# Mixture-of-experts block on one core: first and last pair at fixed addresses, biases picked by a product, block turns in 64-column tiles, more warm products

## What was changed

The first pair is always block 0 with expert 0, and the last always block 7 with expert 7. Their W1 is now loaded at the start at fixed addresses, their W2 read from `w2_all`, and their rows read from `sxT` without `pair_sxT`; the register-driven loads run for pairs 1 to 13. The b1 of all pairs, once three VectorE operations over (pair, chunk, expert), is now a product of the transposed b1 with a one-hot matrix, copied by ScalarE. The counts of pairs and experts move ahead of the slot columns, and the three loads of block registers, once together after `share`, are made one at a time, the first two ahead of it. The turn of a block's rows, once one transpose of 128 columns, is two products with the identity on 64 columns each. `hidden(0)` comes ahead of the turn of block 1. Warm products: 4 to 17 after the queries, 2 to 3 after `attended(0)`, 4 to 10 and 4 to 5 around `bring_gates`. The semaphores of the weights become a ring of 8, and GpSimd splits b2 ahead of the second layernorm's rstd.

```diff
-    AHEAD = 6
+    AHEAD, WRING = 6, 8
     SXTS = 3
     HALF = P // 2
-    WARM, WARM_START = 4, 7
+    WARM, WARM_START = 17, 7
+    LAST = PAIRS - 1
     PARTS = 3
     TURNED = 2
     B2_ROWS = 96
+    B1_ROWS = E * FC
...
+
+
+            sp.dma_start(w1_sb[:, 0, :], w1[0:1, :, :].rearrange("o d f -> d (o f)")).then_inc(w1_fixed_in, 16)
+            sp.dma_start(w1_sb[:, LAST, :], w1[E - 1:E, :, :].rearrange("o d f -> d (o f)")).then_inc(w1_fixed_in, 16)
 
             for h in range(NH):
                 t = slice(h * TH, (h + 1) * TH)
...
             sp.wait_ge(expert_done, 1)
-            for i in range(PAIRS):
+            for i in range(1, LAST):
                 e = expert_of(sp, i)
 
-                if i == 2:
+                if i == 3:
                     sp.wait_ge(rows_in[0], 16)
                     sp.wait_ge(rows_in[1], 16)
                 if i >= AHEAD:
                     sp.wait_ge(h_ps, i - AHEAD + 1)
-                sp.dma_start(w1_sb[:, i, :], w1[bass.ds(e, 1), :, :].rearrange("o d f -> d (o f)")).then_inc(w1_in[i], 16)
+                sp.dma_start(w1_sb[:, i, :], w1[bass.ds(e, 1), :, :].rearrange("o d f -> d (o f)")).then_inc(w1_in[i % WRING], 16)
                 sp.dma_start(w2_sb[:, i, :, :], w2_all[:, bass.ds(e, 1), :, :].rearrange("p o c d -> p (o c) d"))\
-                    .then_inc(w2_in[i], 16)
+                    .then_inc(w2_in[i % WRING], 16)
 
...
             residual_base(1)
-            for h in range(NH):
-                rstd(h, mv2[:, h * TH:(h + 1) * TH, 1], rstd2[:, h * TH:(h + 1) * TH], mv2_done, eps2_done, rstd2_done)
-
-
+
+
+            pool.wait_ge(xb_done, NH)
             pool.wait_ge(b2_in, 16 * PARTS)
             pool.tensor_copy(b2_high[:], b2_sb[:]).then_inc(b2_high_done, 1)
             pool.wait_ge(b2_high_done, 1)
@@ -348,6 +357,9 @@
                 .then_inc(b2_parts_done, 1)
 
             pool.wait_ge(b2_parts_done, PARTS)
+            for h in range(NH):
+                rstd(h, mv2[:, h * TH:(h + 1) * TH, 1], rstd2[:, h * TH:(h + 1) * TH], mv2_done, eps2_done, rstd2_done)
+
...
             act.activation(wr_centred[:], ps[7][:, 0:E], ACT.Copy).then_inc(wrc_done, 1)
+            act.wait_ge(b1T_ps, 1)
+            act.activation(b1T[:], ps[7][0:B1_ROWS, P:2 * P], ACT.Copy).then_inc(b1T_done, 1)
             copy_xnt(0)
...
 
+            act.wait_ge(b1_ps, 1)
+            act.activation(pair_b1[:].rearrange("p i c -> p (i c)"), ps[4][:, 0:PAIRS * FC], ACT.Copy)\
+                .then_inc(pair_b1_done, 1)
...
             dve.tensor_scalar(b2_row_in[:], b2_row[:], 31, None, ALU.bitwise_and).then_inc(b2_row_done, 1)
+            dve.tensor_scalar(b1_row_of[:], b2_row[0:B1_ROWS, :], 2, None, ALU.logical_shift_right).then_inc(b1_row_done, 1)
             dve.tensor_scalar(block_start[:], block_at[:], BLOCK_ROUND, None, ALU.add).then_inc(block_start_made, 1)
             dve.scalar_tensor_tensor(pair_past[:], first_past[:], float(T), first_past[:], ALU.is_ge, ALU.add)\
                 .then_inc(past_made, 1)
             dve.wait_ge(b2_row_done, 1)
             dve.tensor_scalar(b2_expert[:], b2_row_in[:], 1.0, None, ALU.add).then_inc(b2_expert_made, 1)
+            dve.wait_ge(b1_row_done, 1)
+            dve.tensor_scalar(b1_expert[:], b1_row_of[:], 1.0, None, ALU.add).then_inc(b1_expert_made, 1)
 
...
 
             dve.wait_ge(rank_ps, 1)
             dve.tensor_tensor(placed[:], rank, onehot[:], ALU.mult).then_inc(placed_done, 1)
+            dve.wait_ge(past_made, 1)
+            dve.tensor_tensor(begun[:], pair_past[0:B2_ROWS, :, :],
+                              begin[0:B2_ROWS, :].unsqueeze(1).broadcast_to(pe_), ALU.is_gt).then_inc(begun_done, 1)
             dve.wait_ge(placed_done, 1)
             dve.reduce_sum(pos[:], placed[:], AX_X).then_inc(pos_done, 1)
+            dve.wait_ge(begun_done, 1)
+            dve.reduce_sum(begun_no[:], begun[:], AX_X).then_inc(begun_no_done, 1)
             dve.wait_ge(pos_done, 1)
 
             dve.tensor_scalar(start_of[:], pos[:], 0.5 - P / 2, BLOCK_ROUND, ALU.add, ALU.add).then_inc(start_of_done, 1)
+            dve.wait_ge(begun_no_done, 1)
+            dve.tensor_scalar(pair_expert[:], begun_no[0:1, :], 1.0, None, ALU.subtract).then_inc(expert_done, 1)
             dve.wait_ge(start_of_done, 1)
             dve.scalar_tensor_tensor(column[:], start_of[:], BLOCK_ROUND, pos[:], ALU.subtract, ALU.subtract)\
                 .then_inc(column_done, 1)
+
+            dve.scalar_tensor_tensor(pair_block[:], pair_no[0:1, :], 1.0, begun_no[0:1, :], ALU.add, ALU.subtract)\
+                .then_inc(block_done, 1)
             dve.wait_ge(block_start_made, 1)
             dve.tensor_tensor(in_block[:], block_start[:].unsqueeze(1).broadcast_to(tb),
                               start_of[:].unsqueeze(2).broadcast_to(tb), ALU.is_equal).then_inc(in_block_done, 1)
@@ -626,18 +659,17 @@
             for t in range(1, NT):
                 slot_column(t)
 
-            dve.wait_ge(past_made, 1)
-            dve.tensor_tensor(begun[:], pair_past[:], begin.unsqueeze(1).broadcast_to(pe_), ALU.is_gt)\
-                .then_inc(begun_done, 1)
+
+            pick = [B1_ROWS, PAIRS, FC]
+            dve.wait_ge(b1_expert_made, 1)
+            dve.wait_ge(chunk_made, 2)
+            dve.scalar_tensor_tensor(b1_pick[:], begun_no[0:B1_ROWS, :].unsqueeze(2).broadcast_to(pick), b1_expert[:],
+                                     b1_chunk[:].unsqueeze(1).broadcast_to(pick), ALU.is_equal, ALU.mult)\
+                .then_inc(b1_pick_done, 1)
             dve.wait_ge(order_ps, 1)
             dve.tensor_copy(order[:], ps[7][:, 0:NT]).then_inc(order_done, 1)
-            dve.wait_ge(begun_done, 1)
-            dve.reduce_sum(begun_no[:], begun[:], AX_X).then_inc(begun_no_done, 1)
-            dve.wait_ge(begun_no_done, 1)
-            dve.tensor_scalar(pair_expert[:], begun_no[0:1, :], 1.0, None, ALU.subtract).then_inc(expert_done, 1)
-
-            dve.scalar_tensor_tensor(pair_block[:], pair_no[0:1, :], 1.0, begun_no[0:1, :], ALU.add, ALU.subtract)\
-                .then_inc(block_done, 1)
+            dve.wait_ge(block_done, 1)
+            blocks = [0] + [block_of_pair(dve, i) for i in range(1, 2)]
 
 
...
                               in_block[:].unsqueeze(2).broadcast_to([P, NT, PARTS, NT]), ALU.mult)\
                 .then_inc(parts_in_done, 1)
 
-
-            dve.tensor_tensor(of_expert[:], begun_no[:].unsqueeze(2).broadcast_to(pe_),
-                              expert_no[:].unsqueeze(1).broadcast_to(pe_), ALU.is_equal).then_inc(of_expert_done, 1)
-            dve.wait_ge(of_expert_done, 1)
-            dve.tensor_tensor(b1_masked[:], of_expert[:].unsqueeze(2).broadcast_to([P, PAIRS, FC, E]),
-                              b1_sb.rearrange("p e c -> p c e").unsqueeze(1).broadcast_to([P, PAIRS, FC, E]),
-                              ALU.mult).then_inc(b1_masked_done, 1)
-            dve.wait_ge(b1_masked_done, 1)
-            dve.reduce_sum(pair_b1[:], b1_masked[:], AX_X).then_inc(pair_b1_done, 1)
+            blocks.append(block_of_pair(dve, 2))
             dve.wait_ge(gates_ps, 1)
             dve.reduce_sum(slot_gate[:], ps[5][:, 0:PARTS * NT].rearrange("p (k b) -> p b k", k=PARTS), AX_X).then_inc(slot_gate_done, 1)
             dve.wait_ge(slot_gate_done, 1)
@@ -693,33 +717,35 @@
                 dve.tensor_copy(sxT[:, b, :], ps[6 + b % 2][:, 0:P]).then_inc(sxT_done, 1)
 
             def place_sxt(i, b):
-                if i >= SXTS:
+                if i > SXTS:
                     dve.wait_ge(h_ps, i - SXTS + 1)
                 dve.wait_ge(sxT_done, min(i, NT - 1) + 1)
                 dve.tensor_copy(pair_sxT[:, i % SXTS, :], sxT[:, bass.ds(b, 1), :].rearrange("p o s -> p (o s)"))\
                     .then_inc(pair_sxT_done, 1)
 
             def residual(i, b):
-                here = acc[:, bass.ds(b, 1), 0:D].rearrange("p o d -> p (o d)")
+                at = slice(b, b + 1) if i in (0, LAST) else bass.ds(b, 1)
+                here = acc[:, at, 0:D].rearrange("p o d -> p (o d)")
                 if i:
                     dve.wait_ge(res_done, i)
                 dve.wait_ge(e_ps, i + 1)
                 dve.scalar_tensor_tensor(here, ps[HRING + i % ERING][:, 0:D], share[:, i:i + 1], here,
                                          ALU.mult, ALU.add).then_inc(res_done, 1)
...
 
-            dve.wait_ge(block_done, 1)
-            blocks = [block_of_pair(dve, i) for i in range(SXTS)]
-            for i in range(TURNED):
+            copy_sxt(0)
+            for i in range(1, TURNED):
                 copy_sxt(i)
                 place_sxt(i, blocks[i])
             dve.wait_ge(share_done, 1)
             for i in range(PAIRS):
                 if i + TURNED < NT:
                     copy_sxt(i + TURNED)
-                if i + TURNED < PAIRS:
+                if i + TURNED < LAST:
                     place_sxt(i + TURNED, blocks[i + TURNED])
-                if i + SXTS < PAIRS:
```

(77 more changed lines are left out.)

## The computation

```python
# attention: q from the normalised x, k and v from the context, per element
k, q = elu(ctx @ wk + bk) + 1, elu(layernorm(x) @ wq + bq) + 1
attn = q * (k / k_cumsum_over_heads) * v
x1 = x + tanh(g_xattn) * (attn @ wc + bc)
# experts: 8 of them, W1 128x512, W2 512x128
xn2 = layernorm(x1)
probs = softmax(xn2 @ Wr); e = argmax(probs); p_max = max(probs)
out = x1 + tanh(g_ffn) * p_max * (gelu(xn2 @ W1[e] + b1[e]) @ W2[e] + b2[e])
```

## The kernel as it stood

| | |
|---|---|
| time, median of 3 runs (lowest to highest) | 82.93 us (82.58 to 83.72) |
| the profiled execution: its own time, its span | 83.24 us, 81.4 us |
| busy PE / DVE / ACT / POOL | 62.4 / 43.2 / 33.4 / 32.1 us |
| DMA | 14.11 MB, mean 173 GB/s |
| longest shares of the chain that ended last | PE 48%, DVE 27%, DMA 6%, POOL 5% |
| in that chain by line | L883 19%, L899 16%, DVE reciprocal L495 8% |

### Profiler output for the unedited kernel

One profiled execution on the slowest core, in us unless ns is written; L12 is line 12 of the kernel. 1 busy time (PEld: TensorE's weight loads), 2 busy tenths in 40 slices (PEclk: granted clock), 3 DMA queues, 4 the chain that ended last, 5 costly groups with the idle time before them and its releaser, 6 DMA issues.

```text
span 81.4 us, 2031 instructions
## 1 busy us (share of the span) xinstructions
PE 62.4 (77%) x694; PEld 44.4 (55%) x694; DVE 43.2 (53%) x157; ACT 33.4 (41%) x91; POOL 32.1 (39%) x53
## 2 busy tenths in 40 slices
PE   4969998840699778655327999999999999998400
PEld 2235544210448453312007888888999999997300
DVE  5237899999987867999703023433324222232100
ACT  4324795750002259800000553444555666665000
POOL 6206896519001458238778400000000165544630
PEclk9999999999857999999555559999999999999996
DMA  0999999000005131605987989978867798401100
GB/s 16 276 304 307 291 291 240 1 0 0 0 0 137 39 94 57 198 3 153 246 323 249 309 277 354 337 279 256 302 240 246 267 242 267 177 32 36 60 32 0
DMA packets 13689, 14.11 MB, mean 173 GB/s; under 512 B 984, under 2 KB 9456, under 8 KB 13680
## 3 DMA queue, kind: packets, MB, share of 16 engines
q1 hardware_dynamic: 12896, 12.29, 49.1%
q0 software_dynamic: 640, 1.57, 6.8%
q10 hardware_dynamic: 144, 0.13, 0.8%
HBM read 8.49 MB, written 1.57 MB: 124 GB/s over the span
## 4 chain that ended last, share of the span: by engine, by line
PE 48%; DVE 27%; DMA 6%; POOL 5%; issue 4%; DVEq 3%; SPq 2%; ACT 1%; ACTq 0%
PE ps L883 19%; PE ps L899 16%; DVE inv L495 8%; DMA x_sb<-in_x_dram 6%; PE ps L804 3%; PE ps L728 3%; DVEq L230 2%; DVE xn L482 2%; DVE stats L461 2%; DVE kf L490 2%; POOL mv L282 2%; PE ps L733 2%; PE ps L893 2%; PE ps L862 2%; POOL rstd L282 1%
## 5 line engine op out<-in xcount | busy, mean ns | idle before, releaser
L439 ACT ACTIVATE hid<-ps,pair_b 128x128 f32<-128x128 f32 x60 | 17.2, 369 | 23.5 <-PE ps L883 23.5
L883 PE MATMUL ps<-pair_sxT,w_sb 128*64 128x128 f32 x240 | 17.2, 293 | 0.6 <-DVE pair_sxT L699 0.6
L361 POOL DMA_INDIRECT out_dram<-acc,order x8 | 7.8, 972 | 24.1 <-DVE acc L707 24.1
L899 PE MATMUL ps<-w_sb,hid 128*64 128x128 f32 x240 | 16.5, 282 | 0.3 <-ACT hid L439 0.3
L733 PE MATMUL ps<-ones 128*128 128x512 bf16 x38 | 12.0, 438 | 5.1 <-DVE inv L495 2.7
L883 PEld LDWEIGHTS ps<-pair_sxT,w_sb 128*64 128x64 f32 x240 | 15.0, 150 | 0.9 <-DVE pair_sxT L699 0.9
L707 DVE SCALAR_TENSOR_TENSOR acc<-ps,share,acc 128x128 f32 x15 | 5.3, 351 | 16.5 <-PE ps L899 16.5
L899 PEld LDWEIGHTS ps<-w_sb,hid 128*64 128x64 f32 x240 | 13.6, 142 | 0.5 <-ACT hid L439 0.5
L355 POOL DMA_INDIRECT acc<-x_rows,order x8 | 7.9, 990 | 5.1 <-DVE order L633 2.9
L733 PEld LDWEIGHTS ps<-ones 128*128 128x128 bf16 x38 | 3.4, 106 | 9.6 <-DVE inv L495 3.2
L693 DVE COPY sxT<-ps 128x128 f32<-128x128 f32 x8 | 2.3, 291 | 8.3 <-PE ps L728 5.8
(11 more groups left out here) (131 smaller groups left out, 86.5 us busy)
## 6 DMA issues: line engine op xcount, KB each, us to landing
w_sb<-in_w_dram SPq DMA_DIRECT2D x15, 256.0 KB, 4.3
w_sb<-w_all SPq DMA_DIRECT2D x15, 256.0 KB, 4.4
w_all<-in_w_dram SPq DMA_DIRECT2D x4, 512.0 KB, 7.2
c_sb<-in_ctx_dram SPq DMA_DIRECT2D x2, 256.0 KB, 4.1
x_sb<-in_x_dram SPq DMA_DIRECT2D x2, 256.0 KB, 4.5
x_rows<-x SPq DMA_DIRECT2D x2, 256.0 KB, 2.5
x_rows<-xn SPq DMA_DIRECT2D x2, 256.0 KB, 2.3
vcr_sb<-in_vcr_params_dram SPq DMA_DIRECT2D x1, 212.5 KB, 4.9
```

Source lines behind the costliest of these rows:

```text
L361: pool.indirect_dma_start(out=out_rows, out_offset=bass.IndirectOffsetOnAxis(ap=order[:, b:b + 1].bitcast(U32), axis=0), in_=acc[:, b, 0:D ...
L439: last = act.activation(hid[:, i % HIDS, c, :], ps[i % HRING][:, c * P:(c + 1) * P], ACT.Gelu, bias=pair_b1[:, i, c:c + 1])
L883: mm = pe.matmul(ps[i % HRING][j * HALF:(j + 1) * HALF, c * P:(c + 1) * P], w1_sb[:, i, c * P + j * HALF:c * P + (j + 1) * HALF], pair_sxT ...
L899: mm = pe.matmul(to[j * HALF:(j + 1) * HALF, 0:D], hid[:, i % HIDS, c, j * HALF:(j + 1) * HALF], w2_sb[:, i, c, :], start=False, stop=(c = ...
```

## On the chip

Change in run time: -5.1%.

The kernel after the change took 78.88 us (median of 4, 78.78 to 79.08) against 83.09 us for the kernel before in the same comparison (82.58 to 83.72): a ratio of 0.949, 95% interval 0.942 to 0.956. The profiled execution took 78.87 us with a span of 76.9 us, 4.5 us less than the span of before. From one execution of a kernel to another the granted TensorE clock can fall or stay, and the time moved by up to 3.8 us with it, so executions are given with their mean granted clock where that matters.

What follows compares the result with a forecast made beforehand. TensorE was taken to bound the kernel from about 43 us, a chain through VectorE, TensorE and gathered rows before. Gains 1.1 + 3.1 + 1.1 + 0.8 = 6.1 us, less 0.6, left 5.5: 77.4 us, range 75.6 to 79.9.

Steps and rivals of the forecast that it cites:

- The gain in the attention stage: First idle stretch of TensorE, attended(0): 1.5 us back from full clock, less 0.4 for warm products past the reciprocal: 1.1.
- the gain by the turns: Block turns with their b2 products: two 64-column products should cost about 0.22 us, giving 0.8 us over five turns.
- the deduction: 0.6 us taken off for counts now ahead of the order and weights of pairs 3 to 5 waiting for gathered rows.
- the main term: Start of the pairs: hidden(0) some 2 us earlier, hidden(1) ending near 43.9 instead of 46.97 us: 3.1 us.
- the bound named for it: At the start of the pairs, hidden(1) is bounded by block 1's gathered rows, there by 42.23 us at the latest.
- both stretches: Half clock in about 21 to 25 and 39 to 49 us, after TensorE idled; added warm products fill both idle stretches.
- The next result and hidden at full clock: Behind hidden(1), the following result and hidden run at full instead of half clock: 1.1 us.
- The way to slower that was named: Clock falls as TensorE awaits gathered rows; warm products around bring_gates and extra loads delay: near 85 us; slower, chance 0.04.

## Afterwards

### Why the prediction was right, and where its terms were off

The prediction was 77.4 us in a range of 75.6 to 79.9, as the sum of four gains and one deduction, 5.5 us in all. The measured time was 78.88 us, 4.2 us below 83.09. The direction held, and so did the main mechanism, an earlier start of the pairs at full clock. The gain in the attention stage was not there, the gain by the turns was mis-sized, the deduction was not needed, and the size of the main term was right though the bound named for it was not the one that held.

**The main cause.** The gain is the earlier start of the list of pairs at a clock that stays full. Hidden(0), the first step of the first pair, began at 40.59 instead of 43.29 us, 2.70 of the 4.46 us by which the last store came earlier. No single part that was put back alone carries it. With the order of hidden(0) alone put back the kernel took 77.97 us, with the register loads alone 78.99, with the weights' loads held back alone 79.12, all near the 78.88 of the full change; with these three and b1 on VectorE put back together it took 80.76 us and hidden(0) began at 43.31. Two chains lead to the first pairs, VectorE's (b1, register loads, first copy) and the DMA's (gathered rows beside weight loads). With all four parts put back both were late: VectorE's copy ended at 42.66 us and block 1's rows came at 42.83. That a cut in one chain is hidden by the other fits this, but it is argued and not shown: the run with the weights alone issued them later than before, behind block 1's gather. How the 2.7 us divide is open as well. With b1 and the register loads put back hidden(0) came 1.05 us later, counted from the first reciprocal. A part belongs to the fixed addresses, which no run undid: hidden(0) no longer waits for its rows to be placed, so it follows the start of VectorE's copy by 0.35 us (40.24 to 40.59) instead of 0.73 (42.56 to 43.29), with the placing in between:

```profile
42.56 0.30 DVE sxT L693
...
43.01 0.24 DVE pair_sxT L699
```

The ratio of the kernel with all four undone, 0.980 with an interval of 0.949 to 1.012, is a wide one.

**The clock.** The prediction took full clock in both stretches for what the added warm products buy. The clock did stay full (the mean rose from 0.907 to 0.987), but the warm products put alone into the old kernel brought it to 82.21 us, a ratio of 0.990. There TensorE stood idle for 2.34 us behind them with the late start of the pairs, and the clock fell all the same. With only the added ones around the gates taken away from the full change the kernel took 79.70 us, 0.8 more; but in its trace the clock fell before the missing ones could have run, so what they are worth is not shown, though its four executions had mean clocks of 0.927 to 0.952 and those of the full change 0.975 to 0.988. No run has the full change with none of the added ones. In that trace the clock was back 1.8 us behind the start of hidden(0) (half up to 42 us, 0.85 from 42 to 43, full behind 43); before, it stayed at half for 5.7 us behind it, to 49 us. The Trainium skill says in "TensorE: Matmul & The Clock Gate", Part 1, that "the default state is throttled, and activity releases the throttle". The traces agree in direction, with a delay both ways: before, TensorE was idle for 1.81 us up to 37.60, the granted clock fell to 0.50 (1.2 GHz) at about 39 us and stood there to 49 us, although TensorE was busy throughout from 44 us on, and it was 1.00 (2.4 GHz) again from 50 us on.

**The attention stage, predicted 1.1 us, measured nothing.** The forecast took 1.5 us back from the clock and 0.4 off for the overrun of the warm products. The product after the reciprocals did run at full clock, 1.05 us instead of 1.78. But 19 warm products in a row lasted 4.27 us, to 23.13, where its input was ready at 22.2, and the add behind it waits for VectorE's own queue as well: with 12 products in place of 17 TensorE began 1.0 us earlier and the second add came only 0.24 us earlier. The second add was at 26.75 against 26.50 us, the first gather at 36.02 against 36.01; counted from the first reciprocal, 0.11 and 0.35 us earlier. Even with 4 products and full clock, so without the overrun, the second add came only 0.38 us earlier than before (12.20 us behind the reciprocal against 12.58). The step that failed was to take TensorE's time saved in this stage for time on the path, without VectorE's queue between reciprocal and add.

**The start, predicted 3.1 us at the end of hidden(1), measured 3.20** (43.77 against 46.97; the forecast said 43.9). The bound named for it, block 1's rows at 42.23 us, was too late: they were there by 41.02. The size came out by luck, because hidden(1) then waited for another bound, the turn, the copy and the placing of its rows (0.78 us). Only 0.5 of the 3.20 us came from a faster run of the two hiddens: they started 2.09 us apart, hidden(1) held by VectorE's copy and placing.

**The next result and hidden at full clock, predicted 1.1, measured 0.86** (4.06 less 3.20).

**The turns, predicted 0.8 us, measured 0.29** over five pairs (4.35 less 4.06). The turn itself got cheaper as forecast: turn and b2 products together took 0.28 us (0.22 and 0.06) instead of 0.44 (0.26 and 0.18). But `hidden` went from 0.87 to 0.99 us in the chain. Its rows are turned, copied and placed in the same round, and its wait for them stands ahead of its weight loads in the program. The timeline after shows `result`'s weight loads done at 51.24 (50.38 + 0.86), the placing at 51.33, and `hidden`'s weight loads from 51.38:

```profile
50.38 0.86 PEld L942 LDWEIGHTS ps<-w_sb,hid 128*64 128x64 f32 x16
...
51.10 0.23 DVE L723 COPY pair_sxT<-sxT 128x128 f32 x1 [0.21 <-DVE sxT L717]
...
51.38 0.85 PEld L920 LDWEIGHTS ps<-pair_sxT,w_sb 128*64 128x64 f32 x16
```

In the kernel before, the weight loads of `result` ended at 55.62 us (54.77 + 0.85) and the placing at 55.59 (55.36 + 0.23):

```profile
54.77 0.85 PEld L899 LDWEIGHTS ps<-w_sb,hid 128*64 128x64 f32 x16
...
55.36 0.23 DVE L699 COPY pair_sxT<-sxT 128x128 f32 x1 [0.21 <-DVE sxT L693]
```

Both bounds stood together, so a round could lose only a little on TensorE's side before VectorE set it. It went from 2.18 to 2.14 us.

**The deduction of 0.6 us for counts ahead of the order and for late weights was not needed.** The order was ready at 35.03 us against 35.11 before, in spite of the counts ahead of it. The first gather waits for the order and for the write of the normalised rows, and both come at nearly the same time: the waits of the kernel after name the write, done at 35.15, where those of before named the order with 2.9 us. Its chain has no wait for weights behind the first pair. The wait for the write (columns: us in total, times, longest):

```profile
POOL acc L367 <- DMA x_rows<-xn: 5.2, 1, 5.2
```

Measured sum: 0 + 3.20 + 0.86 + 0.29 = 4.35 us, and 0.11 in the rest. What was missing from the gains (1.1 in the attention stage, 0.5 by the turns, 0.24 behind hidden(1)) outweighed the deduction that was not needed, which is why the time lies above the middle of the range.

**The way to slower that was named**, the clock falling while TensorE waits for gathered rows (priced at 85 us), did not happen in the full change, but it is what the kernel with four parts undone (b1, register loads, weights' loads and the order of hidden(0)) did in its trace: 2.07 us of waiting for block 1's rows, a clock of 0.79 from 40 to 42 us and of 0.50 from 42 on, 82.26 us in that execution and 80.76 in the median.

### What to carry to other kernels

Where two chains lead to the start of the work, cut both and try the cuts together: here three single cuts put back cost nothing that could be told, and four put back together cost about 2 to 3 us. When a cut is put back to test it, look in the trace whether the old timing came back: the weights' loads did not come back to their old place between the two gathers. A faster instruction counts only up to the next bound: before adding up TensorE's savings, look at when the engine that feeds it is free. Size a run of warm products so that it ends just before the work it waits for, and don't expect it to save a kernel in which a longer idle time follows. And before a fall of the clock is put down to idle time that an edit made, look which came first.

### What was not expected of the hardware

- The same kernel with the same idle time kept the clock in one execution and not in another: with 4 warm products behind the queries the four executions had mean clocks of 0.933 to 0.986 and took 80.62 to 76.83 us. Where a kernel sits near this edge, one trace doesn't settle what a warm product is worth.
- Warm products cost more just when the clock has fallen: ten took 3.95 us instead of 2.33 and held up the gates behind them, in an execution of 81.67 us where others of the same kernel took 78.59 to 79.48.
- With the warm products around the gates cut from 10 and 5 to 4 and 4, the clock fell at about 35.5 us while warm products were running, ahead of the idle stretch that the edit made.
- Three loads of block registers on VectorE, together, held its queue for 2.36 us before the change and for 1.87, 1.88 and 2.54 us in three kernels with them put back.
